# The last product of two norms on VectorE instead of GpSimd in half the chunks, with a new order of all jobs

**Profiler page.** The page is one execution under the profiler, slowest core; times in us unless marked ns, Lnnn a source line. Parts: engine busy times, 40 slices in busy tenths (PEclk is TensorE's granted clock), DMA queues, the critical chain, the costliest instruction groups (busy, mean ns, idle before and its releaser), DMA issues.

```text
span 916.6 us, 15785 instructions
## 1 busy us (share of the span) xinstructions
PE 774.3 (84%) x5708; PEld 594.0 (65%) x5708; DVE 631.9 (69%) x1255; ACT 468.7 (51%) x645; POOL 500.6 (55%) x417
## 2 busy tenths in 40 slices
PE   4868789989798598838759797799999999999985
PEld 3746667767577476626647575677777777777653
DVE  5658787888567552346455854547999999998854
ACT  2434365565543337624744543766565666665420
POOL 5513143233688850288788878858676767232110
PEclk9967797998577568555658988798999999999987
DMA  6264011110000016420010103631111111000000
GB/s 219 74 226 150 11 52 49 34 50 30 9 22 21 19 42 168 101 51 18 14 29 9 31 11 97 164 84 29 27 27 27 28 27 28 12 11 12 11 11 11
DMA packets 29293, 46.85 MB, mean 51 GB/s; under 512 B 7832, under 2 KB 11800, under 8 KB 28936
## 3 DMA queue, kind: packets, MB, share of 16 engines
q1 hardware_dynamic: 21024, 41.95, 15.1%
q0 software_dynamic: 8192, 3.88, 2.6%
HBM read 23.41 MB, written 22.36 MB: 50 GB/s over the span
## 4 chain that ended last, share of the span: by engine, by line
PE 35%; POOL 20%; issue 12%; ACT 4%; DMA 3%; SPq 2%; DVE 1%; POOLq 0%; ACTq 0%; DVEq 0%
PE slot L922 17%; POOL xs_sorted L1545 11%; POOL yg L1554 4%; PE slot L717 3%; PE slot L905 3%; PE slot L893 2%; POOL rstd_a L1523 2%; ACT frames_or_hid L1090 2%; PE slot L870 1%; PE slot L911 1%; DMA staged<-xs_sorted 1%; SPq L685 1%; PE slot L878 1%; DMA y_sorted<-staged 1%; PE slot L935 1%
## 5 line engine op out<-in xcount | busy, mean ns | idle before, releaser
L1554 POOL DMA_INDIRECT yg<-y_sorted,place x128 | 135.5, 1058 | 54.6 <-issue 41.4
L1545 POOL DMA_INDIRECT xs_sorted<-xs,place x128 | 135.0, 1054 | 39.1 <-issue 37.7
L1316 DVE COPY_PREDICATED slot<-expert_bit,slot 117x512 f32<-117x512 int32 (+2 forms) x192 | 90.4, 471 | 24.9 <-PE slot L922 20.1
L922 PE MATMUL slot<-w_hi,frames_or_hid_hi 128*117 128x512 f32 x256 | 105.3, 411 | 0.0
L922 PE MATMUL slot<-w_lo,frames_or_hid_hi 128*117 128x512 f32 x256 | 102.1, 399 | 0.0
L922 PE MATMUL slot<-w_hi,frames_or_hid_lo 128*117 128x512 f32 x256 | 101.9, 398 | 0.0
L1523 POOL TENSOR_TENSOR rstd_b<-ss_b,power 117x8 f32<-117x8 f32 x32 | 53.4, 1669 | 83.1 <-DVE ss_b L1149 82.9
L1523 POOL TENSOR_TENSOR rstd_a<-ss_a,power 117x8 f32<-117x8 f32 x32 | 55.0, 1718 | 53.3 <-DVE ss_a L1149 53.2
L1528 POOL TENSOR_TENSOR frames_or_hid_lo<-frames_or_hid,frames_or_hid_hi 128x1000 fp32r<-128x1000 f32 x16 | 37.7, 2356 | 68.1 <-ACT frames_or_hid_hi L977 64.6
L1569 POOL TENSOR_TENSOR h<-h_bias,picked 117x512 f32<-117x512 f32 x16 | 24.7, 1543 | 90.7 <-DVE h_bias L1444 90.6
L1090 ACT ACTIVATE frames_or_hid<-slot,kept 128x936 f32<-128x936 f32 x32 | 33.2, 1037 | 64.4 <-PE slot L717 64.4
(11 more groups left out here) (214 smaller groups left out, 2083.9 us busy)
## 6 DMA issues: line engine op xcount, KB each, us to landing
frames_or_hid<-x_dram SPq DMA_DIRECT2D x16, 500.0 KB, 3.7
xs_sorted<-strip_xt SPq DMA_DIRECT2D x24, 256.0 KB, 3.3
staged<-xs_sorted SPq DMA_DIRECT2D x48, 128.0 KB
y_sorted<-staged SPq DMA_DIRECT2D x48, 128.0 KB
h_kept<-h SPq DMA_DIRECT2D x16, 234.0 KB
h<-h_kept SPq DMA_DIRECT2D x16, 234.0 KB
out_dram<-h SPq DMA_DIRECT2D x16, 234.0 KB
xs_sorted<-xs,place POOLq DMA_INDIRECT x128
```

Source lines behind the costliest of these rows:

```text
L922: mm = pe.matmul(ps(name, c)[0:LEN, i, :], tokens[:, k, s % 2, cols(s // 2)], w("w_down")[:, down], start=(n == 0), stop=(n == 5))
L1316: dve.copy_predicated(pairs[:, :, :, 0, :], mask, pairs[:, :, :, 1 << k, :]).then_inc(select_dve, 1)
L1545: pool.indirect_dma_start(xs_dram[g % 2], bass.IndirectOffsetOnAxis(place[0:LEN, q:q + 1], 0), xs[0:LEN, c * SEQS + 2 * p + h, :], None).t ...
L1554: pool.indirect_dma_start(yg[c % 2][0:LEN, 2 * p + half_, :], None, y_dram[g], bass.IndirectOffsetOnAxis(place[0:LEN, q:q + 1], 0)).then_i ...
```

**Starting point.**

| what | value |
|---|---|
| time of the kernel before | 920.32 us |
| the profiled execution's own time | 918.41 us |
| its span | 916.6 us |
| TensorE matmuls busy | 774.3 us (84%) |
| VectorE busy | 631.9 us (69%) |
| GpSimd busy | 500.6 us (55%) |
| ScalarE busy | 468.7 us (51%) |
| mean granted TensorE clock | 0.831 |

**Computes.**

```python
h = relu(einsum('blfd,fd,fdk->blk', windows, filt, W) + b_k)      # 8 taps, 117 frames, 64 channels
h = h + state_space(layernorm(h))     # norm 1: gated scan over time
h = h + binary_moe(layernorm(h))      # norm 2: y = sign(x) @ sign(sum of the experts whose gate is open)
h = h + phase_memory(layernorm(h))    # norm 3: cumulative cos/sin memory, two tanh layers
h = h + top1_moe(layernorm(h))        # norm 4: gelu 64->256, router, one of 8 experts 256->64
# layernorm: (x - mean) / sqrt(var + eps) over the 64 channels
```

**Modification.** The products of norms 3 and 4 in chunks 0 to 7 go from GpSimd to VectorE; those of norms 1 and 2 are there already for all chunks. The expected lengths and the due times of all jobs are new as well, so the order of the jobs in each engine's queue is another one. The instructions themselves are unchanged.

```diff
 ELSEWHERE = {
-    "POOL hid_lo0": ("DVE hid_lo0", 1.17, 762.6, range(0, 16)),
-    "POOL hid_lo1": ("DVE hid_lo1", 1.39, -384.7, range(0, 16)),
-    "POOL xn1": ("DVE xn1", 0.69, -299.9, range(0, 16)),
-    "POOL xn2": ("DVE xn2", 0.69, 335.6, range(0, 16)),
+    "POOL hid_lo0": ("DVE hid_lo0", 1.17, 757.4, range(0, 16)),
+    "POOL hid_lo1": ("DVE hid_lo1", 1.39, 194.8, range(0, 16)),
+    "POOL xn1": ("DVE xn1", 0.69, -548.7, range(0, 16)),
+    "POOL xn2": ("DVE xn2", 0.69, 261.7, range(0, 16)),
+    "POOL xn3": ("DVE xn3", 0.69, 86.6, range(0, 8)),
+    "POOL xn4": ("DVE xn4", 0.69, -704.2, range(0, 8)),
 }
-FRONT_EACH, BACK_FROM, BACK_EACH = 66.69, 1291.8, 49.83
+FRONT_EACH, BACK_FROM, BACK_EACH = 91.6, 1459.7, 127.28
 SORT_DUE = (
-    (518.6, (-601.7, 36.59), (752.1, 52.04), (-295.2, 42.29)),
-    (1052.1, (-155.3, 13.77), (1503.6, 18.51), (485.6, 8.98)),
+    (692.7, (-34.9, 38.86), (732.5, 87.02), (-195.1, 54.2)),
+    (1425.6, (444.3, 5.84), (2033.1, 27.6), (510.7, 39.7)),
 )
...
-    ("POOL gather0", 5.26, 2.0, 227.9, "", "POOL ysum 2"),
-    ("POOL gather1", 5.26, 2.0, 75.6, "POOL gather0", ""),
+    ("POOL gather0", 5.26, 2.0, 369.3, "", "POOL ysum 2"),
+    ("POOL gather1", 5.26, 2.0, 105.7, "POOL gather0", ""),
...
-    ("PE value", 1.42, 0, -105.8, "DVE turn3", ""),
+    ("PE value", 1.92, 0, 336.8, "DVE turn3", ""),
```

More of the change, by code:

```diff
@@ L63 @@
 FRONT = (
[L64 to L72, removed]
[10 rows of a table removed]
@@ L83 @@
[L83 to L86, removed]
[12 rows of a table removed]
[L99 to L104, removed]
@@ L105 @@
-    ("ACT alike", 0.97, 0, 721.0, "PE alike", "PE rank 1"),
-    ("PE rank", 0.8, 0, -176.5, "ACT alike", ""),
-    ("ACT rank", 0.2, 0, 825.5, "PE rank", ""),
+    ("SP load_x", 0.1, 3.0, 389.3, "", "ACT frames_hi 2, POOL frames_lo 2"),
+    ("ACT frames_hi", 1.04, 0, 1836.6, "SP load_x", "PE conv 2"),
+    ("POOL frames_lo", 2.41, 0, 205.5, "ACT frames_hi", ""),
+    ("PE conv", 6.83, 0, 345.7, "POOL frames_lo", ""),
+    ("ACT odd", 1.04, 0, 151.0, "PE conv", "DVE conv 1"),
+    ("DVE conv", 1.35, 0, -1448.4, "ACT odd", "PE turn 1"),
@@ new lines @@
+    ("PE turn", 0.7, 0, -49.4, "DVE conv", ""),
+    ("ACT turn", 0.58, 0, -605.7, "PE turn", "DVE y 2"),
+    ("DVE norm1", 1.59, 0, 31.6, "ACT turn", "POOL xn1 1"),
[10 rows of a table added]
+    ("ACT delta", 2.15, 0, 782.1, "PE delta", "DVE scan 1"),
+    ("PE b", 1.09, 0, -541.5, "DVE turn1", ""),
+    ("DVE b", 1.2, 0, 1000.6, "PE b, ACT x", ""),
+    ("DVE scan", 3.51, 0, 853.0, "DVE b, ACT delta", "PE y 1"),
[12 rows of a table added]
+    ("ACT signs", 0.64, 0, -273.5, "POOL xn2", ""),
+    ("PE gates", 1.32, 0, -629.5, "DVE turn2", ""),
@@ L108 @@
+    ("DVE gates", 1.46, 0, -305.4, "PE gates", ""),
+    ("PE code", 0.67, 0, -37.1, "DVE gates", ""),
+    ("ACT code", 0.55, 0, 1177.3, "PE code", ""),
+    ("PE alike", 1.64, 0, 255.3, "ACT code", ""),
+    ("ACT alike", 0.97, 0, 864.5, "PE alike", "PE rank 1"),
+    ("PE rank", 0.8, 0, -137.3, "ACT alike", ""),
+    ("ACT rank", 0.2, 0, 906.8, "PE rank", ""),
 )
 BACK = (
-    ("SP load_h2", 0.1, 2.5, -588.7, "", "DVE h3 2"),
-    ("POOL gather0", 5.26, 2.0, 227.9, "", "POOL ysum 2"),
-    ("POOL gather1", 5.26, 2.0, 75.6, "POOL gather0", ""),
@@ L113 @@
-    ("POOL ysum", 1.21, 0, -641.5, "POOL gather0, POOL gather1", "DVE h3 1"),
[9 rows of a table removed]
-    ("ACT enc", 1.04, 0, 313.0, "PE enc", "PE phase 1"),
-    ("PE phase", 1.33, 0, -776.7, "ACT enc", ""),
-    ("ACT phase", 1.2, 0, 845.4, "PE phase", "ACT sin 1"),
-    ("PE value", 1.42, 0, -105.8, "DVE turn3", ""),
[L127 to L134, removed]
[13 rows of a table removed]
[L148 to L151, removed]
@@ L152 @@
-    ("DVE prob", 2.09, 0, 376.0, "ACT zth", "PE turn_gate 1"),
[8 rows of a table removed]
[L161 to L166, removed]
+    ("SP load_h2", 0.1, 2.5, -393.3, "", "DVE h3 2"),
+    ("POOL gather0", 5.26, 2.0, 369.3, "", "POOL ysum 2"),
@@ new lines @@
+    ("POOL gather1", 5.26, 2.0, 105.7, "POOL gather0", ""),
+    ("POOL ysum", 1.21, 0, -427.0, "POOL gather0, POOL gather1", "DVE h3 1"),
[9 rows of a table added]
+    ("ACT enc", 1.04, 0, 703.1, "PE enc", "PE phase 1"),
+    ("PE phase", 1.36, 0, -598.9, "ACT enc", ""),
+    ("ACT phase", 1.2, 0, 1358.6, "PE phase", "ACT sin 1"),
+    ("PE value", 1.92, 0, 336.8, "DVE turn3", ""),
+    ("ACT value", 0.6, 0, -134.2, "PE value", "PE attend 1"),
+    ("DVE fold", 1.28, 0, 242.5, "ACT phase", ""),
+    ("ACT sin", 2.45, 0, 185.7, "DVE fold", "PE score 1"),
@@ new lines @@
+    ("PE score", 1.31, 0, 452.8, "ACT sin", ""),
+    ("DVE score", 1.14, 0, 259.7, "PE score", "PE attend 1"),
+    ("PE attend", 2.4, 0, 49.3, "DVE score, ACT value", ""),
+    ("DVE attend", 1.69, 0, -367.2, "PE attend", "DVE bias 2, POOL xn4 1"),
+    ("ACT squares4", 0.64, 0, 699.7, "DVE attend", "DVE squared4 1"),
[13 rows of a table added]
+    ("ACT logits_t", 0.66, 0, 112.0, "PE logits_t", "PE logits 1"),
+    ("PE logits", 1.32, 0, -828.4, "ACT logits_t", ""),
+    ("DVE logits", 2.04, 0, 162.8, "PE logits", "DVE down3 1"),
@@ L167 @@
+    ("ACT zth", 0.27, 0, 175.9, "DVE logits", ""),
+    ("DVE prob", 2.09, 0, 711.6, "ACT zth", "PE turn_gate 1"),
[8 rows of a table added]
+    ("PE turn_gate", 0.41, 0, 734.8, "DVE prob", ""),
+    ("ACT turn_gate", 0.27, 0, 523.3, "PE turn_gate", "PE bias 1"),
+    ("PE bias", 0.95, 0, -820.9, "ACT turn_gate", ""),
+    ("DVE bias", 0.69, 0, 576.8, "PE bias", "POOL h5 1"),
+    ("POOL h5", 1.51, 0, -564.2, "DVE bias, DVE down3", "SP store_out 2"),
+    ("SP store_out", 0.1, 3.0, -478.0, "POOL h5", ""),
 )
 SORT = (
-    ("DVE sums", 0.72, 0, 1828.0, "", ""),
@@ L170 @@
[L170 to L177, removed]
+    ("DVE sums", 0.72, 0, 1885.4, "", ""),
+    ("PE totals", 0.73, 0, -14.9, "DVE sums", ""),
@@ L178 @@
+    ("DVE totals", 1.12, 0, 277.7, "PE totals", ""),
+    ("PE cross", 0.52, 0, -970.3, "DVE totals", ""),
+    ("DVE cross", 3.59, 0, -421.5, "PE cross", ""),
+    ("PE columns", 1.17, 0, -125.8, "DVE cross", ""),
+    ("DVE columns", 1.06, 0, -910.9, "PE columns", ""),
+    ("PE block_gates", 0.92, 0, -324.3, "DVE columns", ""),
+    ("ACT block_gates", 0.5, 0, -569.5, "PE block_gates", ""),
 )
 TABLE_STEP = (
-    ("PE table", 0.65, 0, -137.8, "", ""),
-    ("ACT table", 0.8, 0, -54.5, "PE table", ""),
+    ("PE table", 0.65, 0, -107.2, "", ""),
@@ L182 @@
+    ("ACT table", 0.8, 0, -306.2, "PE table", ""),
 )
 SLOT_STEP = (
[L184 to L187, removed]
+    ("PE slots", 0.73, 0, -361.6, "", ""),
+    ("DVE slots", 1.31, 0, 215.6, "PE slots", ""),
+    ("POOL scatter0", 5.21, 2.0, 165.3, "DVE slots", ""),
+    ("POOL scatter1", 5.21, 2.0, 51.5, "POOL scatter0", ""),
@@ L188 @@
 )
 STRIP_STEP = (
-    ("SP load_strip", 0.2, 3.0, -443.8, "", "PE turn_strip 2"),
-    ("PE turn_strip", 0.73, 0, 174.3, "SP load_strip", ""),
-    ("ACT turn_strip", 1.02, 0, 389.0, "PE turn_strip", "PE block_y 2"),
-    ("PE block_y", 1.29, 0, -598.0, "ACT turn_strip", ""),
-    ("ACT block_y", 1.02, 0, 287.3, "PE block_y", "SP store_strip 2"),
-    ("SP store_strip", 0.2, 3.0, -251.5, "ACT block_y", ""),
+    ("SP load_strip", 0.2, 3.0, -776.8, "", "PE turn_strip 2"),
+    ("PE turn_strip", 0.73, 0, 264.9, "SP load_strip", ""),
@@ L196 @@
+    ("ACT turn_strip", 1.02, 0, 644.7, "PE turn_strip", "PE block_y 2"),
+    ("PE block_y", 1.29, 0, -683.3, "ACT turn_strip", ""),
+    ("ACT block_y", 1.02, 0, 110.2, "PE block_y", "SP store_strip 2"),
+    ("SP store_strip", 0.2, 3.0, -541.4, "ACT block_y", ""),
 )
```

**Outcome.** The kernel now needs 0.9% more time.

The changed kernel takes 925.27 us (median of 6 runs, 922.50 to 927.56), the kernel before in the same comparison 916.90 us (913.35 to 921.23). The ratio is 1.009, with a 95% interval of 1.006 to 1.012.

What follows compares the result with a forecast made beforehand. GpSimd's indirect transfers were taken to set the pace until the last scatter, TensorE from 640 us. 920.3 - 5.2 = 915 us, then less TensorE idle time and gaps closed by the new order gave 913 us, range 896 to 930.

Steps and rivals of the forecast that it cites:

- Sixteen products of 1.04 us leave GpSimd and cost 0.68 us each on VectorE: Norms 3 and 4, chunks 0 to 7: 16 products leave GpSimd; VectorE takes up 11 us, having room early.
- Five of them lie ahead of the last scatter, worth 5.2 us: GpSimd's chain before the second group's last scatter: five products leave, so strips start earlier; 5 x 1.04 = 5.2 us gained.
- The new order of all engines should close a little more of the gaps: All engines' queues: reordering, with some TensorE idle time at the low clock going, takes 915 us to 913 us.
- No order of the other engines can shorten that stretch much: Back from 640 us: TensorE is the limit, 39.10 of 40 us busy at clock 1.00; products moved there bring nothing.
- The forecast's way to the other side: VectorE's fixed queue: eight moved products wait for GpSimd's roots, 21 us lost, half reaching the end; 931 us; slower over 1%: 0.19.

**Why the prediction was wrong.**

The forecast was 913 us, between 896 and 930, and faster than before. The kernel took 925.3 us, slower by 0.9% (0.6 to 1.2%). The main cause of the slowdown is the new order of the jobs, not the move of the products: with the old order and the move alone the kernel took 909.7 us against 915.8 (ratio 0.9942), with the new order and the products back on GpSimd it took 930.7 us (ratio 1.0150). The forecast started from 920.3 us, the median of three runs; the kernel before has 916.9 us in the six runs beside the changed one, and from there the same gain would have led to about 910 us.

- "Sixteen products of 1.04 us leave GpSimd and cost 0.68 us each on VectorE" was right: VectorE's products take 682 ns in the median, GpSimd's busy time fell by 15.4 us, VectorE's rose by 11.7 us.
- "Five of them lie ahead of the last scatter, worth 5.2 us" was right in size. The move alone brought 0.58%, 5.3 us (2.7 to 7.9), in the old order, and 930.7 - 925.3 = 5.4 us in the new one. The path is less exact than the sum. (The last scatter starts at 554.0 us; the one at 552 us, which I took for it, is the last but one.) Counted from the first gather, the last scatter of the old order with the move starts 7.9 us earlier than before (162.8 against 170.7 us), and the last sum of the last chunk 4.7 us earlier (519.8 against 524.5 us). So the end did not follow the scatter one for one, and the near equality of 5.2 and 5.3 is in part luck.
- "The new order of all engines should close a little more of the gaps" is the step that failed. It had no row behind it. Together with the idle time of TensorE I put it at a gain of 2 us; the new order cost about 15 us (930.7 against 915.8 without the move, 925.3 against 909.7 with it).
- Some 6 to 7 us of these 15 lie in the back's loop, where in each round of 24 us every engine does its part of a chunk. "No order of the other engines can shorten that stretch much" looked only at the others and only at shortening: the order of TensorE's own queue lengthened it. A round takes 24.38 us instead of (840.78 - 674.64) / 7 = 23.73 us, because the product for the memory's values stands half a round earlier and TensorE waits up to 0.8 us for the hidden layer's low part before the router's product. With that product alone moved early in the old order, such waits opened and the kernel took 926.4 us instead of 915.8. With the whole new loop in the old order with the move it took 916.3 us instead of 909.7. In the profiled executions the changed kernel is 2.0 us ahead of the kernel before at the last sum of chunk 3 (629.18 against 631.19 us) and 4.8 us behind at that of chunk 15 (912.65 against 907.84 us), which is a loss of 6.8 us in the loop. The old loop put back into the new order gave 0.8 us in the medians of one pair of runs and 5.1 us in the other; in the profiled executions of these pairs the stretch from chunk 3 to chunk 15 became shorter by 6.2 and 4.5 us.
- Some 8 to 9 us lie ahead of the loop: with the old order up to the strips, and the new loop, the kernel took 916.3 us, the changed one 925.3. Between 500 and 600 us TensorE is busy 79.85 us in the changed kernel against 88.23. In that stretch VectorE stands idle 10.4 us before the product of norm 4 of chunk 2, whose input is ready at 507.8 us and whose root GpSimd takes at 520.3 us, behind transfers of other chunks; in the old order with the move GpSimd takes the same root at 510.8 us and VectorE waits 0.46 us. Which single job is worth how much stays open. With that root taken before 8 of the transfers the kernel still took 925.1 us, as VectorE then stood idle 8.9 us before the sum of chunk 4's gathers. With those gathers taken earlier it took 929.9 us, but in that kernel the root came later still, at 529.9 us, so the two holes were never removed together. It is open too whether a part of the 8 to 9 us comes from the new order of the front, which no run tests alone.
- The forecast's way to the other side had VectorE's queue held for roots behind transfers, at 931 us, if the products move. The holds are real, but they do not come from the moved products. With these products on GpSimd the same place held TensorE for 11.3 us instead of 8.2, and the kernel was slower by 5.4 us. The order of GpSimd's queue makes the hold; the engine of the product does not.

**What to carry to other kernels.**

When a diff changes one thing and also reorders everything, run the two apart before anything else: here a gain of 5 us was hidden by a loss of 15. Where queues are fixed ahead of time, look in each queue for a short job that another engine waits for and that stands behind a train of long ones. Look also for the job that fills the wait before each dependent product: even on an engine that is never idle, a job can be worth more by its place than by its length. And do not mend one hole alone and count on its length: here 8.2 us of waiting turned into 9.6 us at the next one.

**What the runs showed of the hardware.**

- A short idle time of TensorE in each round of a dense loop can cost far more than itself. With the values' product moved back in the new order TensorE stood idle up to 1.31 us in each round; the granted clock then fell to 0.50 for some us, was 0.87 in the mean between 640 and 850 us, and a round took 28.3 us instead of 24.4, so that the kernel took 962.7 us. With the same product at the same place and the rest of the loop in the old order too (and one root earlier in GpSimd's queue), that idle time was gone, the clock stayed at 1.00 and a round took 23.8 us. An idle time of up to 1.2 us in each round at another place of the loop (the values' product moved early in the old order) left the clock at 0.99, so the length of the gap alone is not shown to decide. The Trainium skill, in TensorE: Matmul & The Clock Gate, section "What's actually happening", gives the array's clock two levels, 1.2 GHz when it is idle and 2.4 GHz when it is busy; the granted clocks of 0.50 and 1.00, and the matmuls of 0.59 us in place of 0.37 us, agree with two levels.
- The stage before the back is not the same in every execution: with no edit in it, the first indirect gather started between 380.7 and 386.4 us in the profiled executions of the seven kernels with the new order, and between 377.9 and 383.3 us in the four with the old one. Edits worth less than that need the medians of several runs, and a per-round time from the trace says more than one span.
